# Routing-table scatters that outlive the cross attention: two buffers, and the last wait moved to the first load of token ids

## The diff under test

The buffers for the rows and the token numbers become two halves each and move from the cross attention's scope to the scope around it and the experts; the one semaphore becomes two, one for each half. Rounds 0, 1, 2, 4 and 6 use the first half, rounds 3, 5 and 7 the second. A write to a half waits for the earlier scatters from that half. The wait for all scatters goes from the end of the cross attention to the place where the first token numbers are loaded.

```diff
@@ -472,8 +472,6 @@
         rank = s.sb("rank", [P, 4, E])
         ranked = s.sb("ranked", [P, 4, 2, E])
         slot_f = s.sb("slot_f", [P, 4, 2])
-        slot = s.sb("slot", [P, 2 * B], I32)
-        token = s.sb("token_now", [P, 4], I32)
         sh_raw = [s.sb("sw1_raw", [P, KD, H0]), s.sb("sw2_raw", [P, KD, H0]), s.sb("sw3_raw", [P, H0 // P, D])]

         turn_ps = s.ps("turn_ps", [P, BANK])
@@ -503,8 +501,8 @@
             "weights_ready chosen_at_ready chosen_ready either_ready")
         (q.ranks_done, q.count_ready, q.rank_ready, q.ranked_ready, q.slot_f_ready) = s.sems(
             "ranks_done count_ready rank_ready ranked_ready slot_f_ready")
-        (q.slot_ready, q.token_ready, q.table_written, q.slots_kept, q.counts_ready) = s.sems(
-            "slot_ready token_ready table_written slots_kept counts_ready")
+        (q.slot_ready, q.token_ready, q.slots_kept, q.counts_ready) = s.sems(
+            "slot_ready token_ready slots_kept counts_ready")
         q.mask_copied = s.sem("mask_copied")
         x_loaded = [s.sem(f"x_loaded{i}") for i in range(4)]
         x_reloaded = [s.sem(f"x_reloaded{i}") for i in range(4)]
@@ -523,6 +521,18 @@
         q_bank = Bank(NT, [("queries", 7, q.q_lo), ("proj", 13, q.x1_ready)])
         pv_bank = Bank(NT, [("attend", 11, q.att_ready), ("logits", 18, q.logits_ready)])
         HALF = HEADS // KD
+        FIXED = 3
+
+        def table_half(r):
+
+            return r % 2 if isinstance(r, int) and r >= FIXED else 0
+
+        def scattered_before(r):
+
+            if isinstance(r, int):
+                r = sum(table_half(i) == table_half(r) for i in range(r))
+            return r * (16 * 2 * B)
+
         block = s.block()

         @block.sync
@@ -609,17 +619,17 @@

             def scatter(t):

-                r, b = t.round, t.slot
+                r, b, i = t.round, t.slot, table_half(t.round)
                 if b == 0:
-                    if t.after(4):
-                        pool.wait_ge(q.table_written, r * (16 * 2 * B))
-                    pool.tensor_copy(token[:, :], w.token[:, bass.ds(r * B, B)]).then_inc(q.token_ready, 1)
+                    if not isinstance(r, int) or scattered_before(r):
+                        pool.wait_ge(sh.table_written[i], scattered_before(r))
+                    pool.tensor_copy(sh.token[:, i, :], w.token[:, bass.ds(r * B, B)]).then_inc(q.token_ready, 1)
                 wait_apart(pool, k, (q.token_ready, r + 1), (q.slot_ready, r + 1))
                 for c in range(2):
                     pool.indirect_dma_start(
                         out=k.table[:, :],
-                        out_offset=bass.IndirectOffsetOnAxis(ap=slot[:, 2 * b + c:2 * b + c + 1], axis=0),
-                        in_=token[:, b:b + 1], in_offset=None).then_inc(q.table_written, 16)
+                        out_offset=bass.IndirectOffsetOnAxis(ap=sh.slot[:, i, 2 * b + c:2 * b + c + 1], axis=0),
+                        in_=sh.token[:, i, b:b + 1], in_offset=None).then_inc(sh.table_written[i], 16)

             def body(at):
                 run(at, (14, rstd_x1), (9, shift), (2, rstd_x), (11, residual), (22, scatter))
@@ -630,7 +640,6 @@
                                    a[name].rearrange("(c p) n -> p c n", p=P)).then_inc(sh.loaded[i], 16)

             pipeline(pool, NT, DEPTH, 4, body, extra=(10, load_shared))
-            pool.wait_ge(q.table_written, NT * 2 * 16)

         @block.tensor
         def _(pe):
@@ -1002,9 +1011,10 @@
                 dve.tensor_reduce(slot_f[:, :, :], ranked[:, :, :, :], AX.X, ALU.add
                                   ).then_inc(q.slot_f_ready, 1)
                 dve.wait_ge(q.slot_f_ready, r + 1)
-                if t.after(4):
-                    dve.wait_ge(q.table_written, r * (16 * 2 * B))
-                dve.tensor_copy(slot[:, :], slot_f[:, :, :].rearrange("p b c -> p (b c)")
+                i = table_half(r)
+                if not isinstance(r, int) or scattered_before(r):
+                    dve.wait_ge(sh.table_written[i], scattered_before(r))
+                dve.tensor_copy(sh.slot[:, i, :], slot_f[:, :, :].rearrange("p b c -> p (b c)")
                                 ).then_inc(q.slot_ready, 1)
                 dve.tensor_copy(k.slots[:, bass.ds(r * (2 * B), 2 * B)],
                                 slot_f[:, :, :].rearrange("p b c -> p (b c)")).then_inc(q.slots_kept, 1)
@@ -1137,6 +1147,9 @@
                 for n, c, w in (("w1", KD, H0), ("w2", KD, H0), ("w3", H0 // P, D))]
     sh.loaded = [s.sem(f"loaded{i}") for i in range(3)]
     (sh.hi_ready, sh.lo_ready) = s.sems("hi_ready lo_ready")
+    sh.slot = s.sb("slot", [P, 2, 2 * B], I32)
+    sh.token = s.sb("token", [P, 2, B], I32)
+    sh.table_written = [s.sem(f"table_written{i}") for i in range(2)]
     return sh


@@ -1268,6 +1281,8 @@
             def load_ids(t):
                 if isinstance(t.round, int) and t.index == 0:
                     sp.wait_ge(plan.ready, 1)
+                    for i, rounds in enumerate((POS - 3, 3)):
+                        sp.wait_ge(sh.table_written[i], rounds * (16 * 2 * B))
                 row = plan_at(sp, 0, t, ROWS - P)
                 if t.after(4):
                     wait_apart(sp, k, (x_gathered[t.slot], t.round * 16))
```

## The computation

```python
# first layer: cross attention, then experts
x = x + tanh(g_xattn[0]) * cross_attention(layernorm(x), ctx, mask)
xn = layernorm(x)
top_v, top_i = top_k(xn @ gate_w, 2)          # two experts for each token
w = softmax over the two, zero elsewhere
out = sum over experts e: swiglu(xn, ew1[e], ew2[e], ew3[e]) * w[..., e]
x = x + tanh(g_ffn[0]) * (out + swiglu(xn, sw1, sw2, sw3))   # and a shared expert
# second layer: attention with a causal mask, then experts again
```

## Baseline

| what | value |
|---|---|
| median of 3 runs | 1672.9 us |
| lowest and highest | 1668.23 and 1673.3 us |
| the profiled execution's own time | 1668.68 us |
| its span in the profile | 1666.8 us |
| mean granted TensorE clock | 0.9 of full speed |
| TensorE busy | 1395.6 us (84% of the span) |
| VectorE busy | 894.8 us (54%) |
| ScalarE busy | 627.5 us (38%) |
| GpSimd busy | 548.7 us (33%) |

### Profiler output for the unedited kernel

The page is one execution under the profiler, slowest core; times in us unless marked ns, Lnnn a source line. Parts: engine busy times, 40 slices in busy tenths (PEclk is TensorE's granted clock), DMA queues, the critical chain, the costliest instruction groups (busy, mean ns, idle before and its releaser), DMA issues. The chain is left out here.

```text
span 1666.8 us, 29722 instructions
## 1 busy us (share of the span) xinstructions
PE 1395.6 (84%) x8304; PEld 1228.1 (74%) x8305; DVE 894.8 (54%) x2317; ACT 627.5 (38%) x1320; POOL 548.7 (33%) x914
## 2 busy tenths in 40 slices
PE   1698889995099989999999972898888996599998
PEld 1698878884078878888888852887777885488887
DVE  3577756764066542222222213477657664588787
ACT  0355434541034432223232312344434432444443
POOL 1465757775310021111111105666646521000000
PEclk7799978995599999999999995599989898799999
DMA  3212222221164331111111122112212111312110
GB/s 85 88 52 74 58 55 59 56 58 55 34 231 150 102 122 46 50 50 50 50 47 48 51 63 75 45 48 65 64 48 63 42 32 50 96 53 64 51 64 26
DMA packets 116345, 109.22 MB, mean 66 GB/s; under 512 B 30513, under 2 KB 104302, under 8 KB 116238
## 3 DMA queue, kind: packets, MB, share of 16 engines
q1 hardware_dynamic: 104301, 77.92, 15.8%
q0 software_dynamic: 11936, 30.07, 6.1%
HBM read 68.66 MB, written 38.97 MB: 65 GB/s over the span
## 5 line engine op out<-in xcount | busy, mean ns | idle before, releaser
L1316 POOL DMA_INDIRECT expert_x<-xn_scratch,expert_ids x72 | 68.1, 946 | 347.5 <-PE expert_x_ps L1358 150.5
L1403 PE MATMUL expert_y_ps<-expert_w,expert_gatedT 128*128 x576 | 136.3, 380 | 1.0 <-DVE expert_y L1557 1.0
L134 PE MATMUL expert_h_ps<-expert_w_hi,expert_xT 128*128 x288 | 120.4, 418 | 0.0
L2468 DVE SCALAR_TENSOR_TENSOR dense_acc<-dense_y_ps,kept_gates,dense_acc 128x256 f32<-128x256 f32 x256 | 106.3, 478 | 20.4 <-PE dense_y_ps L136 19.2
L1561 DVE TENSOR_TENSOR expert_xT<-expert_x_ps,expert_xT 128x256 fp32r<-128x256 f32 x72 | 30.6, 425 | 155.6 <-ACT expert_xT L1473 155.6
L136 PE MATMUL expert_h_ps<-expert_w_hi,expert_xT 128*128 x288 | 114.1, 396 | 0.0
L135 PE MATMUL expert_h_ps<-expert_w_lo,expert_xT 128*128 x288 | 113.4, 394 | 0.0
L1403 PEld LDWEIGHTS expert_y_ps<-expert_w,expert_gatedT 128*128 128x128 f32 x576 | 103.8, 190 | 12.5 <-issue 1.4
L1550 DVE TENSOR_TENSOR expert_gated<-expert_h_ps,expert_act_h 128x512 f32<-128x512 f32 x72 | 49.8, 692 | 116.1 <-PE expert_h_ps L136 116.1
L571 POOL TENSOR_TENSOR cross_shifted<-cross_masked,cross_rowmax 128x1232 f32<-128x1232 f32 x32 | 72.0, 2251 | 56.7 <-DVE cross_rowmax L930 56.6
L134 PE MATMUL expert_h_ps<-shared_xT,shared_w 128*128 128x512 f32 x128 | 51.1, 399 | 45.8 <-DVE shared_xT L1497 45.8
(11 more groups left out here) (300 smaller groups left out, 4346.1 us busy)
## 6 DMA issues: line engine op xcount, KB each, us to landing
y_scratch<-expert_y SPq DMA_DIRECT2D x72, 128.0 KB, 1.9
expert_w_lo<-in_L_ffn_ew POOLq DMA_DIRECT2D x16, 512.0 KB, 5.6
cross_x<-in_x SPq DMA_DIRECT2D x32, 128.0 KB, 2.2
cross_x_again<-in_x SPq DMA_DIRECT2D x32, 128.0 KB, 2.2
x_scratch<-cross_x SPq DMA_DIRECT2D x32, 128.0 KB, 1.7
xn_scratch<-cross_xn SPq DMA_DIRECT2D x32, 128.0 KB, 2.9
xn1T_scratch<-cross_xn1T SPq DMA_DIRECT2D x32, 128.0 KB
shared_xT<-xn1T_scratch SPq DMA_DIRECT2D x8, 512.0 KB, 3.8
```

What stands on the lines that cost most here:

```text
L134: pe.matmul(out, left[0], right[0], start=start, stop=False, skip_group_check=True)
L1316: pool.indirect_dma_start(out=x[:, i, :], out_offset=None, in_=k.xn[:, :], in_offset=bass.IndirectOffsetOnAxis(ap=ids[:, i:i + 1], axis=0) ...
L1403: mm = pe.matmul(y_ps[:, i, 0:D], gatedT[:, i, c * P:(c + 1) * P], w3[:, bass.ds(expert * W3 + c * D, D)], start=(c == 0), stop=(c == CH - 1))
L2468: ins = dve.scalar_tensor_tensor(out=acc[:, g, j, :], in0=y_ps[:, j, 0:D], scalar=k.gates[:, bass.ds(tile(t, j) * X + e, 1)], in1=so_far, ...
```

## A guess before measuring

The prediction took GpSimd's scatter waits to bound the cross attention's end: 12.0 us between rounds plus 8.2 us of final landing make 20.2 us, perhaps 1 us more, giving 1652 us, range 1645 to 1662 us.

## Measured

Faster: a run takes 1.1% less time than it did.

The change takes the median from 1670.57 us (4 runs, 1666.48 to 1673.3) to 1654.61 us (4 runs, 1647.96 to 1658.17). The ratio is 0.9894 with a 95% interval of 0.9851 to 0.9936, that is 17.7 us, between 10.7 and 24.9 us. The prediction was 1652 us, in a range of 1645 to 1662 us. The profiled execution took 1658.17 us, with a span of 1656.2 us, and is the longest of the four.

The account below looks back on a forecast made before the run.

Parts of the forecast that it names:

- Two buffers let rounds 6 and 7 follow one another: End of cross attention on GpSimd: rounds 6 and 7 scatter without the old waits, ending at 426.1 against 438.1, 12.0 us.
- The final landing wait leaves the path: Behind the last scatter of the cross attention: about 8.2 us of the 15.08 us gap goes, about 7 us stays.
- this way for the sum to fail: At the cross attention's end: if the scope's end waits for GpSimd's outstanding scatters, only about 12 us are won.
- the predicted 20.2: Sum for the end of the cross attention: 12.0 us between rounds plus 8.2 us of final landing wait.
- Perhaps 1 us more from earlier rounds: Cross attention before round 6: earlier rounds wait less for scatters, perhaps 1 us on top of the sum.
- The later stages shift by the same amount: Stages behind the cross attention: they should start earlier by the same amount as the sum, 20.2 us.
- The way to no gain: Stages behind the barrier: a slightly lower granted clock or loads colliding with late scatters give 20 us back, about 1672 us.

## Review

### Why the prediction came out, and which step of it failed

**The main cause.** The time falls because GpSimd no longer waits, between the last rounds, for the scatters of the round before to land. From the slots of round 6 (the table rows that VectorE computes for its tokens) to the next stage the change takes off 15.2 us, and 12.0 of them are this. With the two halves alone, and the last wait back in its old place, the kernel took 0.9936 of the time before (0.991 to 0.9963). In its profile the last scatter is issued 21.8 us after the slots of round 6 were computed, against 33.5 to 33.9 us without the halves. With the last wait alone moved, and one buffer as before, the ratio was 0.9996 (0.9961 to 1.003). So scatters that outlive the scope are the smaller part of the change.

**Two buffers let rounds 6 and 7 follow one another: right, in mechanism and size.** The prediction counted 12.0 us. Between the slots of round 6 and the end of the last scatter the profiles show 33.7 us without the two halves (the mean of three) and 21.8 to 21.9 us with them: 11.9 us. In the changed kernel round 7's scatters start 1.0 us after round 6's last one was issued, and the sixteen scatters run nearly without a gap.

**The final landing wait leaves the path: this is the step that failed.** The prediction took the 8.2 us of landing off the gap of 15.1 us and kept about 7 us for the scope's end. Measured are 11.5 us between the last scatter and the next stage, 11.4 in a second profile, and 11.3 with the last wait alone moved; only 3.1 to 3.6 us are won. GpSimd's own drain, a DRAIN instruction that each engine executes at the end of a block, had stood behind the landing wait, with 5.5 us. With the wait gone it begins while scatters are under way and ends 10.2 us after the last one was issued. Its cost is not the landing alone: with 18.6 us of memsets on GpSimd put behind the last scatter it still took 5.538 us. The prediction had named this way for the sum to fail ("if the scope's end itself waits for GpSimd's outstanding scatters, only about 12 us are won"); it came true for more than half of the term.

The Trainium skill, "Perfetto Trace Analysis", section "DMA Instruction — SWDGE (GPSIMD)", says that the profiled end of such a DMA is the end of descriptor generation, and not of the data's movement. The trace agrees: a scatter's row is 0.96 us long, and the wait for the last landing ends 7.6 to 8.3 us behind the last row. The Trainium skill, "DMA: Bandwidth & Descriptors", section "Anatomy of one DMA — SWDGE (gpsimd) path", gives a fixed cost of about 2.0 us for one DMA on this path. By that, as an estimate for one scatter of 512 bytes by itself, the landing would take about 2 us; behind eight scatters in a row the last one took 7.6 to 8.3 us here, and the measurement decides.

**The first profile hid the miss.** Set side by side, the first two profiles have the next stage 21.0 us earlier (453.18 against 432.19), almost the predicted 20.2. But 5.6 us of that stand ahead of round 6's slots, and a second profile of the kernel before reaches that point at 395.0 us instead of 404.5, one of the kernel before with 96 unused bytes of SBUF at 397.0. From the slots on, the change is worth 15.2 us (48.4 - 33.2), not 20.2. So it is in part luck that the first runs came within 3 us of the forecast of 1652 us: they showed a gain of 17.7 us, and more runs of the same two kernels one of 13.8 us.

**Perhaps 1 us more from earlier rounds: not seen.** From the slots of round 5 to those of round 6 the change took 17.8 us in both profiles; the kernel before took 20.2, 16.4 and, with the unused bytes, 16.5 us.

**The later stages shift by the same amount: not in the profiles.** The chosen experts' stage takes 367.3 and 368.2 us with the change, against 365.2 and 365.5 us before. The kernel before with 96 unused bytes for each partition in the place of the new buffers takes 368.4 us there. Where the granted clock is 1.00 in both, its three groups of hidden-layer matmuls take 418, 396 and 394 ns instead of 415, 394 and 391. So the place that the buffers take in SBUF, and not the scatters under way, costs about 2 us; up to 1 us more is a stretch at the lower clock, which also differs between the two profiles of the change. The sum corrected by the runs is 15.2 less about 2, some 13 us, inside both measured intervals: 10.7 to 24.9 us in the first runs, and 8.8 to 18.8 us around 13.8 us in the later ones. The causal attention behind the experts took 433.1 and 435.2 us in the two profiles of the change at a mean granted clock of 0.82, against 425.9 and 428.7 us at 0.84 and 0.83 before. How much of that, if anything, the change adds stays open.

**The way to no gain did not happen.** The prediction feared that a lower granted clock or late scatters would give the 20 us back. The granted clock does vary between executions of the same program, and the time with it, by 20 us (1648.65 us at 0.908 and 1668.24 us at 0.896, both before the change). That the causal attention had its lowest clock in the profiles of the change fits the fear in part, but with the 96 unused bytes alone it was 0.82 there too, and with the two halves alone 0.83. Nothing shows that the change sets the clock, and 13.8 us of gain remain.

### What to carry to other kernels

Before you count a removed wait as won, look at what stands behind it: an engine's drain at the end of a block, or a join of all engines, can have a cost of its own and take the wait over. Where scatters of one round hold back the next, a second buffer is worth more than moving the last wait. Read such tails from an event within the same trace (here the slots of round 6) and not from the start of the profile, and profile the kernel before twice: here two executions of it differed by 9.5 us at that point.

### What the runs showed of the hardware

GpSimd's drain took exactly 5538 ns at the end of the cross attention in every profile in which the scatters had landed, whether they had been waited for or not. At the end of the causal attention's main block it took 5622 ns in the kernel before, although the last indirect DMA there had started at 1314.5 us and the drain started at 1404.7. At the end of the chosen experts' block, again before the change, it took 8592 ns: the queue came to it at 958.1 us, the last gather was issued from 958.36 to 959.31, and the drain ended 7.4 us behind that. In three blocks without an indirect DMA it took 198 to 690 ns. And 96 bytes of unused SBUF ahead of the operands made matmuls of 391 to 415 ns, on fp32r operands, 2 to 3 ns longer at the same granted clock of 1.00; which of the operands' addresses does it was not tried.
